# Graph attention stage: tanh issued two units ahead of exp on ScalarE, and GpSimd's small negation put in front of its sigmoid pass

**Profiler page.** How to read it: one execution, slowest core, us unless ns; L and a number is a source line. 1 busy time by engine, 2 the same in 40 slices (tenths; PEclk the granted TensorE clock), 3 DMA queues, 4 the chain that set the end, 5 groups by cost and what they waited for, 6 DMA issues and landing times.

```text
span 739.4 us, 17847 instructions
## 1 busy us (share of the span) xinstructions
PE 685.2 (93%) x7096; PEld 609.4 (82%) x7096; DVE 562.9 (76%) x949; ACT 440.5 (60%) x570; POOL 233.6 (32%) x184
## 2 busy tenths in 40 slices
PE   8999999999999967899998999999999999999895
PEld 7878888888888866788887888888885899999885
DVE  4768888888888769999999999999986734333325
ACT  4733334344334589899999999999975212121112
POOL 1600010000000044857787768584910000000000
PEclk9999999999999996999999999999999999999999
DMA  7105453443533324787777777777728499999973
GB/s 225 61 13 215 156 187 113 172 169 113 195 145 135 122 113 168 293 323 296 319 299 301 311 307 293 286 303 310 299 117 359 184 423 426 425 426 428 428 312 114
DMA packets 30664, 182.75 MB, mean 247 GB/s; under 512 B 3600, under 2 KB 9104, under 8 KB 9104
## 3 DMA queue, kind: packets, MB, share of 16 engines
q1 hardware_dynamic: 30608, 181.95, 62.4%
HBM read 100.15 MB, written 81.79 MB: 246 GB/s over the span
## 4 chain that ended last, share of the span: by engine, by line
PE 45%; issue 24%; ACT 24%; DVE 5%; POOL 1%; DMA 1%; POOLq 0%; DVEq 0%; ACTq 0%
PE banks L964 12%; PE banks L937 11%; ACT eb L707 9%; PE banks L1059 7%; ACT eb L702 5%; PE banks L1072 4%; ACT eb_more L707 4%; PE banks L946 4%; ACT eb_more L702 3%; ACT att L715 2%; PE banks L1131 1%; PE banks L923 1%; PE banks L978 1%; DVE eb_more L1461 1%; PE banks L919 1%
## 5 line engine op out<-in xcount | busy, mean ns | idle before, releaser
L1072 PE MATMUL banks<-att,xw 128*64 128x128 f32 x2048 | 125.7, 276 | 0.0
L1072 PEld LDWEIGHTS banks<-att,xw 128*64 128x64 f32 x2048 | 110.5, 137 | 10.5 <-issue 10.5
L1470 DVE COPY att<-banks 128x1536 f32<-128x1536 f32 (+1 forms) x64 | 110.2, 1723 | 7.6 <-PE banks L1059 5.9
L1059 PE MATMUL banks<-ident,eb 128*128 128x128 f32 x704 | 91.5, 285 | 23.6 <-ACT eb L707 22.5
L1181 PE MATMUL banks<-ring,emb 128*64 128x128 f32 x1920 | 109.1, 274 | 3.5 <-DMA ring<-att_dram 3.2
L1181 PEld LDWEIGHTS banks<-ring,emb 128*64 128x64 f32 x1920 | 104.5, 137 | 6.2 <-DVE scratch L1657 4.0
L1059 PEld LDWEIGHTS banks<-ident,eb 128*128 128x128 f32 x704 | 80.0, 145 | 34.8 <-ACT eb L707 28.2
L964 PE MATMUL banks<-vhl,att_hl 128*128 128x512 f32 (+1 forms) x512 | 101.9, 346 | 0.6 <-ACT att_hl L634 0.6
L1461 DVE CUSTOM_DVE_ANT_0 eb<-eb,adjt 128x2048 f32<-128x2048 f32 x43 | 99.9, 2324 | 2.7 <-POOL eb L528 2.7
L528 POOL TENSOR_SCALAR eb<-eb 128x2048 f32<-128x2048 f32 x43 | 82.1, 1909 | 47.3 <-DVE hmax L1461 45.4
L937 PE MATMUL banks<-khl,qcur 128*128 128x512 f32 x384 | 95.1, 397 | 1.6 <-DVE qhl L1267 1.6
(11 more groups left out here) (161 smaller groups left out, 927.2 us busy)
## 6 DMA issues: line engine op xcount, KB each, us to landing
att_dram<-att SPq DMA_DIRECT2D x60, 1024.0 KB, 4.8
ring<-att_dram SPq DMA_DIRECT2D x30, 2048.0 KB, 22.3
adjt<-in_adj SPq DMA_DIRECT2D x16, 1024.0 KB, 6.7
adjm_dram<-msk SPq DMA_DIRECT2D x16, 1024.0 KB, 4.8
adjt<-adjm_dram SPq DMA_DIRECT2D x16, 1024.0 KB, 7.2
x_sb<-in_x SPq DMA_DIRECT2D x4, 512.0 KB, 5.3
out<-ob SPq DMA_DIRECT2D x8, 256.0 KB, 2.2
wqkv<-in_wqT SPq DMA_DIRECT2D x1, 256.0 KB, 4.0
```

What stands on the lines that cost most here:

```text
L1059: last = pe.transpose(bank[n][:, t * P:(t + 1) * P], slot(m, h)[:, j * P:(j + 1) * P], ident[:])
L1072: last = pe.matmul(bank[4 + KC * b + c][m * E:(m + 1) * E, 0:P], xw[:, j, h * E:(h + 1) * E], att[:, h, j * P:(j + 1) * P], start=(j == 0) ...
L1470: dve.tensor_copy(att[:, h, first * CH:].rearrange("p (b n) -> p b n", b=NCH - first), banks0123[:, first:]).then_inc(attB, 1)
```

**Old kernel.**

| | before |
|---|---|
| median time | 741.16 us |
| profiled execution's own time | 741.17 us |
| its span | 739.4 us |
| PE busy | 685.2 us (93%) |
| DVE (VectorE) busy | 562.9 us (76%) |
| ACT (ScalarE) busy | 440.5 us (60%) |
| POOL (GpSimd) busy | 233.6 us (32%) |
| chain that ended last | PE 45%, issue 24%, ACT 24%, DVE 5%, POOL 1% |
| ACT busy from 320 to 340 us (graph stage) | 20.00 of 20.00 us |
| DVE, PE, POOL busy from 320 to 340 us | 19.45, 18.41, 14.11 us |

**Reference program.**

```python
h = jnp.maximum(_layernorm(x), 0.0)
x = x + _L0_gnn_ref(h, adj, adj, ...)        # softmax(q k^T * scale + 2 adj) v
h = jnp.maximum(_layernorm(x), 0.0)
x = x + _L1_gnn_ref(h, adj, adj, ...)        # the graph layer, below; x is (2048, 256), 4 heads of 64

Xw  = jnp.einsum('hnd,hde->hne', Xh, W)
f1  = jnp.einsum('hnd,hd->hn', Xw, V[:, 0, :, 0])
f2  = jnp.einsum('hnd,hd->hn', Xw, V[:, 1, :, 0])
sig = jax.nn.sigmoid(f1[:, :, None] + f2[:, None, :])
att = masked_softmax(adj * sig, adj != 0)     # per head, over 2048 columns; local and long range are equal here
Xa  = jnp.einsum('hij,hjd->hid', att, Xw)
# batch norm, MLP, batch norm, then a second pass with the same att, MLP, batch norm
```

**Patch.** ScalarE's order becomes tanh of unit u+2, copy of u-1, exp of u. In the first tile only exp of unit 0 stands between tanh of unit 2 and tanh of unit 3, and tanh of unit 4 comes after exp of unit 1. The wait for the masked adjacency to have been stored moves with tanh of unit 4. In the last tile the copy of the first unit stands ahead of the exp of the second. GpSimd now does the negation of unit u and then the sigmoid pass of u+2. At the start its order becomes: negation 0, sigmoid 1, sigmoid 2, negation 1, sigmoid 3, negation 2, and so on. VectorE, TensorE and the DMA queues keep their programs.

```diff
@@ GpSimd
             def tile_d(i, m, last=False):
                 for h in range(H):
+                    negate_max(i, m, h)
                     if h < 2:
                         sigmoid(i, m, h + 2, True)
                     elif not last:
                         sigmoid(i + 1, m + 1, h - 2, True)
-                    negate_max(i, m, h)
 
             sigmoid_part(LATE, tanh_ready, sig_ready)
-            for h in range(H):
+            negate_max(0, 0, 0)
+            sigmoid(0, 0, 1, False)
+            sigmoid(0, 0, 2, False)
+            negate_max(0, 0, 1)
+            sigmoid(0, 0, 3, True)
+            for h in range(2, H):
                 negate_max(0, 0, h)
-                if h + 1 < H:
-                    sigmoid(0, 0, h + 1, False)
-            sigmoid(1, 1, 0, False)
-            sigmoid(1, 1, 1, False)
-            negate_max(1, 1, 0)
-            sigmoid(1, 1, 2, True)
-            for h in range(1, H):
-                sigmoid(*((1, 1, 3) if h == 1 else (2, 2, h - 2)), True)
-                negate_max(1, 1, h)
-            for i in range(2, T - 1):
+                sigmoid(1, 1, h - 2, True)
+            for i in range(1, T - 1):
                 tile_d(i, i)
             tile_d(T - 1, T - 1, last=True)
@@ ScalarE
             def tile_d(i, m, first=False, last=False):
+
                 for h in range(H):
                     if h == 0 and first:
                         exp(i, m, h)
+                        continue
+                    if h == 1 and first:
                         tanh_first(3)
-                        for n in range(2):
-                            act.wait_ge(adjm_out[n], 16 * (T // 2))
-                        continue
-                    if h == 0:
-                        tanh(i, m, 3)
+                    elif h < 2:
+                        tanh(i, m, h + 2)
                     elif not last:
-                        tanh(i + 1, m + 1, h - 1)
+                        if first and h == 2:
+                            for n in range(2):
+                                act.wait_ge(adjm_out[n], 16 * (T // 2))
+                        tanh(i + 1, m + 1, h - 2)
                     if h == 0:
                         copy_eT(i - 1, H - 1)
                         exp(i, m, h)
-                    elif last:
+                    elif last and h > 1:
                         exp(i, m, h)
                         copy_half(i, h - 1)
+                    elif last:
+                        copy_half(i, h - 1)
+                        exp(i, m, h)
                     else:
                         copy_eT(i, h - 1)
                         exp(i, m, h)
```

**Forecast.** ScalarE was taken to bound the graph stage at 4.38 us per tanh; exps gain 1.9 us, the end gives back about half, so 741.2 - 0.9 is 740.3, and a chance of less wait makes it 740.0 us, range 737.2 to 743.8.

**Outcome.** The edit hardly moved the run time (-0.39%).

The kernel after the change takes 739.32 us (738.96 to 739.89, 10 runs), the one before 741.24 us (740.57 to 745.04, 10 runs). The ratio is 0.9961 with a 95% interval of 0.9945 to 0.9977. The medians lie 1.9 us apart and the ratio says 2.9, because four of the ten runs of before took 743 to 745 us. The two profiled spans are 2.1 us apart.

The account below looks back on a forecast made before the run.

Parts of the forecast that it names:

- ScalarE bounds the stage: Graph stage: one tanh starts 4.38 us after the last with hardly any idle time, so reordering can't shorten the steady state.
- the 2.28 us wait goes: Near the stage's start: ScalarE's one large wait, before an exp and ended by a negation, should vanish.
- no second pair of sigmoid passes in a row follows: GpSimd after the start: no second double sigmoid pass follows, so the 2.28 us wait should go.
- a new wait comes at unit 1: Start: negation 1 sits 2.3 us behind the maximum of unit 2; exp of unit 1 starts 0.4 us later.
- all exps up to the last tile come 1.9 us earlier: ScalarE in the graph stage: the start's effects together put all exps up to the last tile at -1.9 us.
- the last tanh gives about half back at the end: Last tile: last tanh, before the second exp, gives back about half; transposes of the third unit come 0.9 us earlier.
- the sum is 740.3: Whole kernel: 741.2 us less the 0.9 us left at the end of the stage is 740.3 us.
- 740.0 with some luck: Whole kernel: some chance that the start has less wait than thought takes 740.3 to 740.0 us.
- The feared way to 744 us: Sigmoid-negation-maximum cycle loses its slack: 0.06 us on 60 units adds 3.6 us, giving 744; slower overall had chance 0.24.

**Why the prediction was right, and which terms were mis-sized.**

The measured outcome, 741.24 to 739.32 us, is a gain of 2 us or so, and its main cause is GpSimd's order. With the sigmoid pass first, 30 of the 64 negations came just after VectorE's next maximum pass had begun, and ended with it, 2.3 us later; ScalarE paid for that once, with a 2.28 us wait at unit 5. With GpSimd's new order alone the kernel took 738.13 us (0.9955 of before), that wait was gone and the graph stage was 2.80 us shorter. With that order given up at unit 8, a wait of 1.31 us on a negation appeared exactly there and the kernel took 740.29 us. ScalarE's shorter lead did not add to this; it gave about half back, and the whole change has a stage only 1.42 us shorter.

Point by point:

- That ScalarE bounds the stage and the order of its operations can't shorten the steady state: right. The forecast put the steady state at nothing, though, and it gave 0.5 us. In both kernels ScalarE repeats every 4.36 to 4.37 us (exp of unit 5 to exp of unit 60: 240.27 us before, 239.77 after, over 55 units). The 0.5 us goes with GpSimd's order, not with ScalarE's. With GpSimd's new order alone the stretch took 239.82 us. Where GpSimd's new order was given up at unit 8, the stretch from exp of unit 8 to exp of unit 60 took 227.24 us, as before the change (227.18) and not as after it (226.70). How the order does that is not shown.
- That the 2.28 us wait goes: right, and right as to why. The forecast said that no second pair of sigmoid passes in a row follows. Without that pair (units 6 and 7) the negation of unit 5 takes 0.21 us, and exp of unit 5 starts 2.1 us earlier (297.10 against 299.19 us). The first pair (units 4 and 5), behind which a maximum pass took 3.87 us, was not the reason: with it kept and the negation put first only from unit 5 on, the wait was gone too, and the kernel took 739.06 us (0.9977).
- That a new wait comes at unit 1: right. Exp of unit 1, counted from tanh of unit 1, started 0.28 us later (forecast 0.4) after a wait of 2.07 us, though one tanh had left its way. The two maximum passes in a row held its negation for 2.19 us.
- That all exps up to the last tile come 1.9 us earlier: right at the start and too small at the end. Counted from tanh of unit 1 it was 1.96 us at unit 5 and 2.46 us at unit 60; the difference is the 0.5 us of the steady state, the term that was mis-sized.
- That the last tanh gives about half back at the end: right. Exp of unit 60 came 2.46 us earlier, the transposes of unit 62 only 1.42 us (both counted from tanh of unit 1), so 1.04 us was given back; forecast was a shift of 0.9 us left over, measured 1.42. With both last tanh passes put back ahead of the last tile's first exp, the gain was gone: the stage was 0.04 us shorter than before and the ratio 1.0013 (0.9998 to 1.0027).
- That the sum is 740.3, and 740.0 with some luck: 739.32 measured. The luck meant, less wait at the start, did not come (2.07 us). Against 740.3 the kernel is 1.0 us faster. Of this 0.5 us is the stage. Another 0.5 us of the 2.1 us between the profiled spans lies behind the stage, in the second pass over the attention tiles (its first product starts 1.56 us earlier, the kernel ends 2.1 us earlier); this was not forecast and its cause is not shown. From the transposes of unit 63 to the end of the span the kernel before took 186.0 us, and the six kernels with GpSimd's order changed, in whole or in part, took 185.4 to 185.6. So the number was as near as it was with two terms of half a microsecond put at nothing.
- The feared way to 744 us, a cycle of sigmoid pass, negation and maximum pass that overtakes ScalarE: did not happen. Near the end of the stage the maximum passes start at 521.33, 525.65, 529.97, 534.37 and 538.75 us, 4.36 us apart, which is ScalarE's pace, and GpSimd waited for a tanh ahead of 60 sigmoid passes, 131 us in all. The negation's 0.21 us falls while VectorE still copies or does its small operations.

What ScalarE's part did: it needs GpSimd's part, for alone it made the kernel take 844.65 us, each unit becoming 6.17 us long (tanh, sigmoid pass, negation and exp one after the other). On top of GpSimd's part it took a tanh from in front of the exps and gained nothing by it: with and without it, exp of unit 1 starts 10.31 us after tanh of unit 1, when negation 1 is there, and the time of the tanh became waiting (2.07 us against 0.18). By unit 60 the exps were 0.44 us later than with GpSimd's part alone, mostly by one wait of 0.38 us for transposes at unit 4, and the end gave back the rest of 1.38 us. An attempt to remove the 2.07 us by putting negation 1 ahead of the sigmoid pass of unit 2 took that wait away and brought 3.4 us of waits for TensorE's transposes, since the double sigmoid pass then held the maximum of unit 2 and VectorE's copy behind it; the stage was 1.40 us longer than with the change as it is.

**What to carry to other kernels.**

When a tiny operation on one engine takes ten times its usual time, see which pass of another engine it ends with, and put it in front of the long pass that keeps it from its turn; but count on the path only what the bounding engine waits for, here 2.3 us of the 61 us that GpSimd saved. A shorter lead on the bounding engine takes an operation from in front of everything, and gives it back where the pipeline fills and drains: look at the first and the last units, not at the steady state. Try the two halves of such a change apart; here one half alone had the shorter stage (281.66 against 283.04 us) and the shorter time.

**What the runs showed of the hardware.**

A pass of GpSimd and a maximum pass of VectorE (two inputs in SBUF) don't overlap: whichever came second was stretched by about what was left of the first. A sigmoid pass of 1.90 us took 3.46 us, a maximum pass of 2.28 us took 3.88 and 3.97 us, and a negation of 0.21 us took 2.19 to 2.36 us, while VectorE's copies from PSUM ran beside sigmoid passes in 1.75 us. The Trainium skill says the same in SBUF — State Buffer, section "SBUF: two separate sides": a VectorE instruction with two SBUF inputs and a GpSimd instruction that reads SBUF need the same pair of ports, under an exclusive lock that the first to start holds for its whole instruction. The trace agrees in each of these rows.

What I had not expected is that the place of a 0.2 us negation, with the same passes around it, decides between 76.0 and 15.3 us of GpSimd time in the stage (15.4 us with GpSimd's order changed alone), and that a negation put straight behind a sigmoid pass got its turn ahead of the next maximum pass (525.43 us against 525.65 us) and cost VectorE nothing that can be seen.
